# Output, cross attention and expert choice of a batch placed in pieces inside the next batch's attention, by query halves, with the causal select on GpSimd

## What was changed

Query blocks are taken in halves of four. A batch's output projection, cross attention and expert choice are cut into some 60 short pieces a half, and all engines walk through one list that puts them after chosen score units of the next batch's attention (units 0 to 111 of 192); the next batch's projections stand in the third group, and the first pass of a batch's first group in the last group of the batch before. Of the last batch the first half of the pieces stands in its own last group, the second behind it. Batch loops are unrolled. The second pass now goes through all key blocks of the first query half and then through those of the second; one PSUM bank takes the products with the values, one half after the other, and three banks go round among scores and pieces. The bf16 masking matmul is gone: after the exponentials of a diagonal step GpSimd sets the later keys' probabilities to zero in place (affine_select), and the products wait for that. There are two buffers of probabilities instead of three, the ropes of keys and queries go by way of device memory, GpSimd issues the saves of the projections, and a block's maxima over earlier and over own keys are kept apart and joined at the end.

```diff
-S2_STEPS = [(j, c) for j in range(NT) for c in range(2) if c == 1 or j < NT // 2]
-N_S2 = len(S2_STEPS) * HG
+
+S2_STEPS = [(j, 0) for j in range(NT // 2)] + [(j, 1) for j in range(NT)]
 N_PV = len(S2_STEPS)
-LAG = 1
+N_S2 = N_PV * HG
+ENDS = (NT // 2 - 1, N_PV - 1)
+DIAG = [j * P >= c * HALF for j, c in S2_STEPS]
...
+def first_scores_after(k):
+
+    if k < FIRST:
+        return []
+    t0 = S2_TIME[k - 1] / S2_TIME[N_S2 - SPARE] if k > FIRST else -1.0
+    t1 = S2_TIME[k] / S2_TIME[N_S2 - SPARE]
+    return [n for n in range(N_S1) if t0 < S1_TIME[n] / S1_TIME[-1] <= t1]
...
+def border_half(b, hf):
+
+    t, p = hf * HT, hf * 2
+    return [("o1", b, t), ("o1", b, t + 1), ("o1", b, t + 2), ("o2", b, p), ("o1", b, t + 3), ("o3", b, p), ("o2", b, p + 1),
+            ("st1", b, p), ("o3", b, p + 1), ("ag1", b, p), ("st1", b, p + 1), ("mask", b, hf), ("no1", b, p),
+            ("ag1", b, p + 1), ("gap", b, 0), ("c1", b, p), ("no1", b, p + 1), ("gap", b, 0), ("c1", b, p + 1), ("gap", b, 0),
+            ("c2", b, hf), ("c2b", b, hf), ("c2m", b, hf), ("c2s", b, hf), ("gap", b, 0), ("c3", b, hf), ("c3r", b, hf),
+            ("c4", b, p), ("c4", b, p + 1), ("st2", b, p), ("ag2", b, p), ("st2", b, p + 1), ("ag2", b, p + 1), ("no2", b, p),
+            ("gap", b, 0), ("r1", b, p), ("no2", b, p + 1), ("gap", b, 0), ("r1", b, p + 1), ("gap", b, 0), ("r2", b, hf),
+            ("r2m", b, hf), ("r2s", b, hf), ("r2d", b, hf), ("r2e", b, hf), ("r2f", b, hf), ("r2g", b, hf), ("r2h", b, hf),
+            ("r2i", b, hf), ("r2j", b, hf), ("r2k", b, hf), ("r2l", b, hf), ("r3", b, hf), ("r3a", b, hf), ("r3b", b, hf), ("r3c", b, hf),
+            ("r3d", b, hf), ("r3e", b, hf), ("r3f", b, hf), ("r3g", b, hf)]
+
+
+def projections_half(b, h):
+
+    return [("x", b, (0, h)), ("x", b, (1, h)), ("qr", b, h), ("ckv", b, h), ("q", b, (0, h)), ("qrh", b, h), ("q", b, (1, h)),
+            ("qrl", b, h), ("k", b, (0, h)), ("kr", b, h), ("k", b, (1, h)), ("krh", b, h), ("v", b, 2 * h), ("krl", b, h),
+            ("v", b, 2 * h + 1)]
+
+
+def spread(at, pieces, start, stop):
+    for n, piece in enumerate(pieces):
+        at[start + n * (stop - start) // len(pieces)].append(piece)
+
+
+EXTRAS = [[[] for _ in range(NG * N_S2)] for _ in range(B)]
+for b_ in range(B):
+    if b_ > 0:
+        spread(EXTRAS[b_], border_half(b_ - 1, 0) + border_half(b_ - 1, 1), 0, 112)
+    if b_ < B - 1:
+        spread(EXTRAS[b_], projections_half(b_ + 1, 0) + projections_half(b_ + 1, 1), 2 * N_S2 + 2, 3 * N_S2 - 3)
+    else:
+        spread(EXTRAS[b_], border_half(b_, 0), 3 * N_S2 + 23, 4 * N_S2)
+BEFORE = projections_half(0, 0) + projections_half(0, 1)
+AFTER = border_half(B - 1, 1)
...
+RING, RING_BEFORE = (4, 5, 7), (0, 1, 2, 3, 4, 5)
+BANK, HAD = {}, {}
+
+
+def take_bank(item, ring, held):
+    bank = ring[len(held) % len(ring)]
+    BANK[item] = bank
+    HAD[item] = held[-len(ring)] if len(held) >= len(ring) else None
+    held.append(item)
...
-        pT = at("pT", [P, 3, HG, HALF], F32, r1)
...
+        pT = at("pT", [P, 2, HG, HALF], F32, pT_at)
+        vaug = at("vaug", [P, 2, NT, NH, HD + 1], F32)
+        oT_at = region(O_SLOTS * T * 4)
+        oT = at("oT", [P, O_SLOTS, T], F32, oT_at)
...
+                    elif kind in ("ag1", "ag2"):
+                        k, p = int(kind[2]) - 1, n % 2
+                        pool.wait_ge(s_agg, LN[q])
+                        two = slice(2 * p, 2 * p + 2)
+                        pool.tensor_scalar(ve[:, k, two], mv[:, k, two, 1], EPS, None, ALU.add).then_inc(s_ve, 1)
+                        pool.wait_ge(s_ve, LN[q])
+                        pool.tensor_tensor(rstd[:, k, two], ve[:, k, two], nhalf[:, 0:2], ALU.pow).then_inc(s_pow, 1)
+                    elif kind == "r3g":
+                        m = halves_before(b, n)
+                        pool.wait_ge(s_meta, 2 * (m + 1))
+                        pool.wait_ge(s_x2b, m + 1)
+                        pool.wait_ge(s_slot, 2 * (m + 1))
+                        hold(m)
+                        for t in range(HT):
+                            for k, rows in enumerate((x2, x2b)):
+                                pool.indirect_dma_start(
+                                    out=xs[:, :], out_offset=bass.IndirectOffsetOnAxis(slots[:, k, t:t + 1], 0),
+                                    in_=rows[:, t, :], in_offset=None).then_inc(s_sc, 16)
...
+                def cut(b, g, u):
+                    if DIAG[u]:
+                        s = step_no(b, g, u)
+                        pool.wait_ge(s_exp, (s + 1) * HG)
+                        pool.affine_select(pT[:, s % 2, :, 0:P], pT[:, s % 2, :, 0:P], [[0, HG], [1, P]], ALU.is_ge, 0.0,
+                                           base=0, channel_multiplier=-1).then_inc(s_cut, 1)
+
+                for q in BEFORE:
+                    piece(q)
+                for b in range(B):
+                    for g in range(NG):
+                        for u in range(N_PV):
+                            for h in range(HG):
+                                for q in extras(b, g, u * HG + h):
+                                    piece(q)
+                            cut(b, g, u)
...
+                def bank_free(item):
+                    had = HAD[item]
+                    if had is None:
+                        return
+                    if had[0] == "s2":
+                        pe.wait_ge(s_exp, had[1] * NG * N_S2 + had[2] + 1)
+                    else:
+                        pe.wait_ge(s_pc_by[TAKEN_BY[had[0]]], TAKEN[had])
...
-                    diag = q0 == j * P
+                    item = ("s2", b, g * N_S2 + k)
+                    o = ps[:, BANK[item], 0:q1 - w0]
+                    if k == 0:
+                        pe.wait_ge(s_mx, (group_no(b, g) + 1) * 16)
+                        pe.wait_ge(s_kb[0], b * 160 + 64 + 32 * g)
+                    if k == 8 * HG:
+                        pe.wait_ge(s_kb[1], b * 160 + 64 + 32 * g)
+                    bank_free(item)
                     pe.matmul(o, kas[:, g % 2, h, j * P:(j + 1) * P], qs[:, g % 2, h, w0:q1], start=True, stop=False)
-                    ins = pe.matmul(o, kbs[:, h, j * P:(j + 1) * P], qs[0:KROWS, g % 2, h, w0:q1],
-                                    start=False, stop=not diag)
-                    if diag:
-                        ins = pe.matmul(o[:, q0 - w0:q0 - w0 + P], idb, mask_k, start=False, stop=True)
-                    ins.then_inc(s_s2, 1)
...
+                    pe.matmul(o, kbs[:, h, j * P:(j + 1) * P], qs[0:KROWS, g % 2, h, w0:q1],
+                              start=False, stop=True).then_inc(s_s2, 1)
...
+                    b, g, u = STEPS[s]
                     j, c = S2_STEPS[u]
                     q0, q1 = max(j * P, c * HALF), (c + 1) * HALF
-                    if u == 0 and g > 0:
-                        pe.wait_ge(s_oT, b * NG + g)
-                    pe.wait_ge(s_exp, (b * NG + g) * N_S2 + (u + 1) * HG)
-                    last = S2_STEPS.index((3, 0)) if c == 0 else N_PV - 1
+                    if j == 0 and s > 0:
+                        pe.wait_ge(s_oT, group_no(b, g) * 2 + c)
+                    if DIAG[u]:
+                        pe.wait_ge(s_cut, CUTS[s])
+                    else:
+                        pe.wait_ge(s_exp, (s + 1) * HG)
                     for h in range(HG):
-                        ins = pe.matmul(ps[h * 32:h * 32 + HD + 1, 6 + c, q0 - c * HALF:HALF],
-                                        vaug[:, j, g * HG + h, :], pT[:, u % 3, h, 0:q1 - q0],
-                                        start=j == 0, stop=u == last, tile_position=(0, h * 32))
+                        ins = pe.matmul(ps[h * 32:h * 32 + HD + 1, 6, q0 - c * HALF:HALF],
+                                        vaug[:, b % 2, j, g * HG + h, :], pT[:, s % 2, h, 0:q1 - q0],
+                                        start=j == 0, stop=u == ENDS[c], tile_position=(0, h * 32))
...
+                    s1_unit(0, 0, n)
+
+                for b in range(B):
+                    for g in range(NG):
+                        for u in range(N_PV):
+                            for h in range(HG):
+                                s2_unit(b, g, u, h)
+                                for nxt, n in units_after(b, g, u * HG + h):
+                                    s1_unit(*nxt, n)
+                                for q in extras(b, g, u * HG + h):
+                                    piece(q)
+                            if step_no(b, g, u) > 0:
+                                pv_step(step_no(b, g, u) - 1)
+                pv_step(len(STEPS) - 1)
+                for q in AFTER:
+                    piece(q)
...
+                def probs(b, g, u, h):
+                    j, c = S2_STEPS[u]
+                    q0, q1 = max(j * P, c * HALF), (c + 1) * HALF
+                    w0 = min(q0, q1 - WIDE)
+                    s, k = step_no(b, g, u), u * HG + h
+                    if h == 0 and s >= 2:
```

(103 more changed lines are left out.)

1294 lines of the change are left out of this document (552 added, 742 removed).

## The computation

```python
c_kv = x @ W_kv_down
k_rope = rotary(c_kv @ W_k_rope); q_rope = rotary(x @ W_q_rope)
k = (c_kv @ W_k_up).heads; v = (c_kv @ W_v_up).heads; q = (x @ W_q).heads
scores = (q k^T + q_rope k_rope^T) / sqrt(48); scores = where(causal, -inf, scores)
x = layernorm(x + softmax(scores) v @ W_o)
x = layernorm(x + cross_attention(x, ctx, mask))     # one head of 256, 77 keys
probs = softmax(x @ Wr.T); topw, topi = top_k(probs, 2); topw /= sum(topw)
x = layernorm(x + sum_e gates_e * (silu(x @ w1_e) * (x @ w3_e)) @ w2_e)
```

## Where the time went without the edit

| what | value |
|---|---|
| median of three runs | 1722.85 us |
| the profiled execution, its span | 1723.3 us |
| TensorE matmuls, busy | 1422.0 us, 83% of the span |
| VectorE, busy | 858.6 us, 50% |
| ScalarE, busy | 645.5 us, 37% |
| GpSimd, busy | 247.4 us, 14% |
| DMA, moved | 131.92 MB, mean 77 GB/s |
| chain that ended last | TensorE 58%, VectorE 21%, issue 6%, DMA 5% |

### One profiled run, no edit

The page is one execution under the profiler, slowest core; times in us unless marked ns, Lnnn a source line. Parts: engine busy times, 40 slices in busy tenths (PEclk is TensorE's granted clock), DMA queues, the critical chain, the costliest instruction groups (busy, mean ns, idle before and its releaser), DMA issues.

```text
span 1723.3 us, 27042 instructions
## 1 busy us (share of the span) xinstructions
PE 1422.0 (83%) x7580; PEld 970.4 (56%) x7581; DVE 858.6 (50%) x2633; ACT 645.5 (37%) x1327; POOL 247.4 (14%) x296
## 2 busy tenths in 40 slices
PE   4789998757999876799997579998618999999990
PEld 3445555534555554355555345555517888888870
DVE  3576543756565275655527576552563333333325
ACT  2125454212455521155552115554233333333323
POOL 5000000303000030300003030000051222222224
PEclk9669899866899996599998759999658999999995
DMA  4922210292221029222102832213151111111118
GB/s 139 232 50 38 38 40 2 110 177 71 38 38 40 1 110 171 76 38 38 28 14 98 159 99 38 38 40 146 50 171 47 52 50 51 49 50 51 52 37 295
DMA packets 87665, 131.92 MB, mean 77 GB/s; under 512 B 14881, under 2 KB 46753, under 8 KB 87393
## 3 DMA queue, kind: packets, MB, share of 16 engines
q1 hardware_dynamic: 73872, 100.91, 25.2%
q0 software_dynamic: 7936, 24.20, 3.8%
q10 hardware_dynamic: 5744, 5.43, 1.0%
HBM read 70.34 MB, written 40.98 MB: 65 GB/s over the span
## 4 chain that ended last, share of the span: by engine, by line
PE 58%; DVE 21%; issue 6%; DMA 5%; SPq 4%; POOL 2%; ACT 2%; DVEq 1%; ACTq 0%; POOLq 0%
PE ps L952 12%; PE ps L661 9%; PE ps L939 7%; DVE nmax L1142 7%; PE ps L676 7%; PE ps L662 6%; PE ps L640 6%; DMA kas<-scr_k 4%; PE ps L619 3%; DVE own_block L1151 3%; DVE nmax L1139 2%; SPq L503 2%; PE ps L960 2%; PE ps L665 1%; SPq L487 1%
## 5 line engine op out<-in xcount | busy, mean ns | idle before, releaser
L1010 ACT ACTIVATE pT<-ps 128x512 f32<-128x512 f32 (+3 forms) x768 | 365.1, 491 | 521.1 <-PE ps L665 391.5
L640 PE MATMUL ps<-kas,qs 96*128 96x512 f32 (+2 forms) x768 | 272.9, 451 | 91.0 <-DVE nmax L1151 43.6
L661 PE MATMUL ps<-qs,kas 97*128 97x512 f32 (+2 forms) x768 | 325.2, 424 | 0.3
L662 PE MATMUL ps<-qs,kbs 96*128 96x512 f32 (+2 forms) x768 | 278.2, 362 | 0.0
L1142 DVE TENSOR_REDUCE nmax<-ps 128x1 f32<-128x512 f32 (+3 forms) x256 | 227.2, 888 | 35.3 <-PE ps L640 33.0
L640 PEld LDWEIGHTS ps<-kas,qs 96*128 96x128 f32 x768 | 152.7, 236 | 158.4 <-DVE nmax L1151 94.0
L661 PEld LDWEIGHTS ps<-qs,kas 97*128 97x128 f32 x768 | 154.2, 201 | 141.1 <-ACT pT L1010 107.9
L1151 DVE CUSTOM_DVE_ANT_0 own_block<-ps,tri_q,nmax 128x128 f32<-128x128 f32 x448 | 149.5, 350 | 78.2 <-DVE nmax L1142 55.8
L676 PE MATMUL ps<-pT,vaug 128*17 128x512 f32 (+3 forms) x1536 | 160.9, 499 | 0.0
L662 PEld LDWEIGHTS ps<-qs,kbs 96*128 96x128 f32 x768 | 152.9, 199 | 6.4
L432 POOL TENSOR_TENSOR rstd<-ve,nhalf 128x4 f32<-128x4 f32 x16 | 16.3, 1020 | 931.5 <-DVE ve L1189 931.5
(11 more groups left out here) (197 smaller groups left out, 1856.7 us busy)
## 6 DMA issues: line engine op xcount, KB each, us to landing
xb<-xs SPq DMA_DIRECT2D x72, 129.0 KB, 2.1
scr_q<-stg SPq DMA_DIRECT2D x16, 512.0 KB, 3.2
scr_k<-stg SPq DMA_DIRECT2D x16, 512.0 KB, 3.3
qs<-rs SPq DMA_DIRECT2D x32, 256.0 KB, 7.5
kas<-rs SPq DMA_DIRECT2D x32, 256.0 KB, 7.2
qs<-scr_q SPq DMA_DIRECT2D x64, 128.0 KB, 5.1
kas<-scr_k SPq DMA_DIRECT2D x64, 128.0 KB, 5.9
kbs<-scr_k SPq DMA_DIRECT2D x64, 128.0 KB, 3.6
```

What stands on the lines that cost most here:

```text
L640: ins = pe.matmul(ps[:, slot + bank, 0:n_k], qs[0:KROWS, g % 2, h, i * P:(i + 1) * P], kas[0:KROWS, g % 2, h, k0:k0 + n_k], start=True, st ...
L661: pe.matmul(o, kas[:, g % 2, h, j * P:(j + 1) * P], qs[:, g % 2, h, w0:q1], start=True, stop=False)
L662: ins = pe.matmul(o, kbs[:, h, j * P:(j + 1) * P], qs[0:KROWS, g % 2, h, w0:q1], start=False, stop=not diag)
L1010: act.activation(pT[:, u % 3, h, 0:q1 - q0], ps[:, s2_bank(n), q0 - w0:q1 - w0], ACT.Exp, scale=ATT_SCALE).then_inc(s_exp, 1)
```

## Expected

TensorE was taken to limit inside attention, latency between batches. From 1723 us, savings of 220, 25 and 50 gave an ideal 1428; 110 us of waits made it 1540 us, 8 in 10 between 1465 and 1645.

## Timing with the edit

Faster: a run takes 7.4% less time than it did.

The changed kernel takes 1595.36 us (median of four runs, 1592.23 to 1604.96) against 1721.19 us before (four runs): a ratio of 0.9265, 95% interval 0.9219 to 0.9311. The profiled execution spans 1592.9 us.

A forecast was written before the change was run, and what follows sets the result against it.

The forecast's parts named there:

- TensorE's share stays, the latency goes, which saves 220 us: Between batches, each of three 131 us borders shrinks to TensorE's share, about 57 us at full clock: 220 us saved.
- 25 us saved after the last batch: Of 107 us before the experts, half the chain still follows and experts' weights must be loaded and split: 25 us saved.
- The 512 masking matmuls, at most 50 us: In attention, the 512 masking matmuls go; their weight loads average 99 ns, so some 50 us at most are saved.
- 110 us, 13 per cent of the merged work, lost to waits: Of about 835 us merged work, 110 us lost waiting on GpSimd, fewer probability buffers, shared score banks and VectorE's maxima.
- The sum: Whole kernel: 1723 less 220, 25 and 50 gives an ideal 1428 us; with 110 us of waits, 1540 us.
- The way to end slower: Each of 128 diagonal steps waits 2.5 us behind GpSimd's scatters: 320 us, about 1750 us in the end; slower 0.07.

## Afterwards

### Why the prediction was right, and 55 us too low

The kernel became faster by 7.35%, 1595 us where 1540 were forecast and 1465 to 1645 allowed. The main cause is that the chain of short steps after each batch's attention runs between the next batch's scores: with the same pieces put behind one score unit, instead of spread over 112, and all else of the change kept, the kernel took 1732.7 us, 0.36% more than before the change, so that all of the gain was gone. The gap between two batches' exponentials fell from 131 to 3.6 us.

- *TensorE's share stays, the latency goes, which saves 220 us.* Right in kind. Four attentions and three gaps between batches, without the masks, were put at 835 us of work on TensorE; it was busy 847 us of the 974 us from the first to the last exponential. The saving was overrated: each gap of 131 us was to shrink to 57, but that share had been read from 117 us of it. Over the whole gaps TensorE was busy 86 to 89 us at a granted clock of 0.74 to 0.77, 64 to 69 at full clock, which by the same reckoning gives an estimated 200 us.
- *25 us saved after the last batch.* About right: the way from the last exponential to the experts' first product fell from 109.5 to 87.3 us, 22 less.
- *The 512 masking matmuls, at most 50 us.* Right as a bound: putting the mask back costs 2.7 us in a group without pieces, 43 us in sixteen. As a saving it was counted in full, and that was wrong. In the kernel before, the select in place of the mask brought 1.5% (1697.5 us); in the profiled execution, the fastest of its four, the stretch from the first to the last exponential was 35 us shorter. In the changed kernel the select was a loss of 66 us (1529.4 us with the mask on TensorE). Once its wait was gone, the kernel took 1522 us with the select and 1527 with the mask, no difference that the runs could tell; the stretch took 911.7 and 922.6 us in the profiled executions, 11 us for the missing mask.
- *110 us, 13 per cent of the merged work, lost to waits.* The prediction named the products' wait for GpSimd among these, without a size of its own. The eight indirect scatters of half a batch are issued in one go and hold GpSimd's queue for 10.8 us; the selects, with which GpSimd zeroes the later keys of a diagonal block, stand behind them in the same queue, and the products with the values behind the selects. That made 58.4 us of idle TensorE in seven bursts: 45.9 us in six of them between the first and the last exponential, and 12.5 us in the seventh, after the last one. In the 10 us after the burst that was looked at, TensorE's granted clock was 0.51. With six bursts issued one scatter at a time, and the seventh moved behind the last select, the stretch fell from 973.7 to 911.7 us, the way to the experts from 87.3 to 77.3, and the kernel to 1522.4 us, which beats both kernels.
- *The sum.* The stretch from the first to the last exponential became 106.7 us shorter, where the sum had 220 + 50 - 110 = 160. The missing 53 us are not the scatters' wait alone, since the 110 us were allowed for such waits. With the 200 us from above, and with the 11 to 35 us that the missing mask was worth, 104 to 128 us were lost, by this estimate: the two savings were put 35 to 59 us too high, the losses were about as large as allowed, and 62 us of them are the one wait. With that wait gone the stretch was 168.7 us shorter than before, within 9 us of the 160. That is luck: losses of some 42 to 66 us, instead of 110, then make up for the two savings.
- *The way to end slower.* The prediction named the mechanism, selects behind GpSimd's scatters, but charged 2.5 us to every one of 128 diagonal steps. It struck seven times, with up to 12.5 us, because scatters come in bursts. A mean over all steps could not show that; the program's text, in which eight scatters follow one another without a select between them, could have.

The part that scatters play is shown from two more sides. The same burst of eight, moved whole to where four steps without a diagonal block follow, took 1543.3 us, which is 52 of the 73 us that issuing them apart had won; there the layer norm's powers stood behind it instead, and TensorE's wait for what VectorE makes of them was 20.8 us in the stretch, where it was 9.2 with the scatters apart. And with the mask on TensorE, the kernel took 1529.4 us with the burst and 1527.3 us with the scatters apart: where nothing urgent stands behind them, it does not matter how they are issued.

The Trainium skill, page "GPSIMD Engine Reference", section "Key points", says of GpSimd "Use for indirect/gather DMAs (only option)". No run here tried another engine for the scatters; the runs separated them in time instead.

What keeps the 43 us of the masks from the total is known in part. With the scatters apart in both kernels, TensorE was busy 829.5 us in the stretch with the select and 861.4 us with the mask, but idle 82.2 and 61.2 us, and its mean granted clock was 0.95 and 0.97. So some 21 of the 43 us come out of idle time, some 11 go with the clock, and 11 remain. Why TensorE waits less when it has more to do is open. The last group of the third batch shows a part of it: with the mask it took 45.2 us at a clock of 1.00, and TensorE waited 1.4 us for the loads of the next heads; without it 52.4 us at 0.85, with 4.7 us of waits. Sending the row of maxima by another queue (1520.4 us) or also earlier (1524.4 us) changed nothing that can be measured: in the second case the waits for that row and for the next keys fell from 19.5 to 14.1 us in the stretch, and the one for the projections' low parts rose from 7.7 to 13.5 us.

### What to carry to other kernels

A latency-bound stage is worth hiding inside the compute-bound stage of the next item, and the work that stays on the limiting engine is a good first measure of what is left. When a step on the critical path is moved to an engine that seemed idle, read what else that engine's queue holds in order, and how long its longest run without a break is: the run counts, not the busy share. Break such runs up, or put them where nothing urgent follows, before judging the move.

### What the runs showed of the hardware

- An indirect scatter of 128 rows took GpSimd 0.96 to 1.12 us in the bursts inside the attentions, and 0.3 us more to the next one; eight are 10.8 us with what stands around them, and nothing else of GpSimd's queue ran between them. In the last burst of the kernel before and of the changed kernel some took up to 1.97 us; why is open. A select over 128 x 512 float32 in place takes 0.64 us.
- An idle stretch of TensorE costs more than itself: after 4.85 idle of 7 us the granted clock was 0.51 over the next 10 us. Removing 55.6 us of waits made the kernel 73 us faster, and TensorE's busy time in the four batches 18 us shorter for the same matmuls.
- A 128 x 128 bf16 matmul that the profile shows with 235 ns, since such times overlap, adds 2.7 us to a group of 32 in the changed kernel, 84 ns each, when it replaces the select; in the kernel before, the select in its place took 1.6 us off a group.
